# A graph stage's start: ranks from half of a comparison matrix, first edges on another engine, first transfers in two queues

## The chip, the cores and the metric

The kernel runs as one program on the 8 cores of a Trainium2 chip. Each core computes 2 of the 16 batches with the same instructions; there is no traffic between the cores. The metric is the device time in microseconds of the slowest core, as the median of several executions. TensorE is written PE in the profile, VectorE DVE, ScalarE ACT and GpSimd POOL. SP is the engine that issues most transfers (SyncE), and a name with a q (SPq, ACTq) is that engine's issuing of transfers.

## The reference, cut to what matters

The model is one layer of three parts in a row, each added to its input: a graph attention over sorted neighbourhoods, a causal self-attention with 32 heads, and a mixture of 16 experts with 2 shared ones. All of the change is in the start of the first part:

```python
q = floor((coords - cmin) * (1023 / (cmax - cmin + 1e-6)))      # 512 points, 3 coordinates
keys = [morton(q), morton(q[1,0,2]), hilbert(q), hilbert(q[1,0,2])]
idx  = [argsort(k) for k in keys]                               # stable: a tie goes by position
pos  = min(max(0, i - 5) + arange(10), min(512, i + 6) - 1)     # windows of 10 around i
neigh = feats[idx[pos]]                                         # per method, 512 x 10 x 32
allf = stack([concat(center, neigh - center) per method])[perm] # 256 channels, in float16
# heads of 32 channels: scores, softmax over the 10, product, linear 256 -> 64, convolution,
# instance norm, leaky relu, maximum over the 10; twice, the second time with the first's output
```

The rank of a point in a sorting order is the number of points with a smaller key, plus the number of points before it with an equal key.

## The kernel before

**Stages.** A first block (prepare) computes the features and the sort keys. Then the graph stage, the self-attention and the experts run as one block of five engine programs; each engine's order is that of its code, and semaphores tie the engines to each other. The order within the graph stage is written out by hand.

**Graph stage.** It makes four passes: layer 1 for batches 0 and 1, then layer 2 for both. A pass is 11 steps (STEPS) of 16 blocks of 3 points, so there are 44 steps, in slots 0 to 43 and some more to drain. In slot s the engines do scores(s) on PE, fold(s) and maxima(s) on DVE, shift(s) on POOL, exponentials(s) on ACT, and later parts of earlier steps: scale and expand of s-2, the transposition flip of s-3, the product of s-4, its copy of s-5. What else is to be done once or per pass is hung behind slots by the table in side_tasks (lines 491 to 572).

**Sorting (lines 902 to 982, 1085 to 1123).** There are four sorting orders (methods) per batch. The keys lie as columns, one point per partition, in four tiles of 128 points. PE transposes them into rows, and ACT copies each row into `krow` (row_copy, line 820). compare(b, i) on DVE compares all 512 points with the 128 points of tile i, for each method: greater-than for the columns up to the tile (line 1095), greater-or-equal for those after it (line 1097), and, for the tile's own columns, a separate equality into `tie` (line 1098). ties(b) on POOL keeps of these the half above the diagonal (line 747). count_ranks(b) on PE sums over the partitions by products with a column of ones: five products for each of 16 sums, 80 per batch (lines 954 and 955). ranks(b) copies the sums out of PSUM (line 1103). one_hot(b, j) makes permutation matrices from them (line 1108), and sort(b) multiplies the features by these (line 963). ACT copies the sorted features (sorted_copy, line 831), PE shuffles them (line 982), and ACT writes them into `ext`, with five repeated columns behind (ext_copy, lines 840 and 841).

**Differences and their transfers (lines 665 to 691, 754 to 776).** edges(p) on POOL writes the first six positions and the last two with six small operations (lines 764, 766, 771). differences(q, i) computes neighbour minus centre for one step, in chunks q of four steps; DVE_PIECES names those that DVE does, for chunk 0 the steps 1 and 3. chunk(q, part) on SP waits for the two differences of a part and issues four transfers (line 690), one for each group of 32 partitions, into the area from which the score products read. The first part of chunk 0 waits for the edges too. The chunk is 64 bytes per block and head group wide.

**Order around step 0.** Before slot 0, DVE does compare(0, 0..3), split(0) (the features in three bf16 parts), ranks(0), one_hot(0, 0..3), compare(1, 0) and compare(1, 1), and the differences of steps 1 and 3. Behind slot 0 come compare(1, 2) and compare(1, 3), behind slot 1 split(1), behind slot 2 ranks(1), and behind slots 2 and 3 two one_hot(1, j) each. POOL does ties(0), edges(0), the differences of steps 0 and 2, then slot 0. ACT does its eight row copies, two copies to float16 (ctr16_copy), sorted_copy(0) and ext_copy(0), then slot 0.

**After the graph stage.** Line 1202 writes its output x1. Only then does SP ask for the weights of the next groups (line 1331), as their memory is taken until then.

## Time and profile before

| what | us |
|---|---|
| three runs | 399.95, 401.0, 413.1 (median 401.0) |
| the profiled execution's own time | 399.24 |
| its span on core 0, the slowest | 397.4 |
| spans of the other cores | 384.3 to 395.6 |
| PE busy | 283.4 (71%) |
| DVE busy | 243.4 (61%) |
| POOL busy | 148.9 (37%) |
| ACT busy | 130.2 (33%) |

The profile page lists busy time per engine, and the span in forty slices of 9.9 us: in the slices from 50 to 99 us PE's busy share is three to six tenths. Its list of the chain that ended last follows the work back from the last instruction, at each step to what released it. A share of 37% of this chain is PE, 16% issuing by SP, 15% DVE. A high busy share does not say that an engine bounds a stage; the rows of single stretches do. The granted clock is PE's clock as a share of 2.4 GHz.

### The profile page before, as it was taken

How to read it: one execution, taken by the hardware profiler on the slowest of the kernel's cores; microseconds unless marked ns; L12 is line 12 of the kernel's file. 1: busy time of each engine (PE TensorE's matmuls, PEld its weight loads, DVE VectorE, ACT ScalarE, POOL GpSimd, SP SyncE). 2: the span in 40 equal slices, each digit the busy share in tenths (PEclk: the TensorE clock that was granted, in tenths of full speed). 3: DMA queues.
4: the chain of work that ended last, by engine and by line, in shares of the span. 5: the costliest groups of instructions: out<-in, count | busy, mean ns of one | idle time of the engine just before them, and what ended most of it. 6: DMA issues, size and time to landing. Idle time of an engine off the chain costs nothing.

```text
span 397.4 us, 12854 instructions; the slowest of 8 cores (384.3 to 397.4 us)
## 1 busy us (share of the span) xinstructions
PE 283.4 (71%) x5192; PEld 209.6 (53%) x5192; DVE 243.4 (61%) x852; ACT 130.2 (33%) x393; POOL 148.9 (37%) x293
## 2 busy tenths in 40 slices
PE   0020533446879987899969979619999999659965
PEld 0020521344668775688756969605566766426431
DVE  6998988499758887787774796551332243236101
ACT  0910501102535543666654745500211111102101
POOL 0570414465599655795376753222000000000000
PEclk9999958556896998699989996856999999968988
DMA  3378000425057511751058889939699999999960
GB/s 31 25 212 251 5 2 0 54 34 63 2 79 113 96 36 15 112 65 19 4 76 175 166 187 238 272 117 274 162 273 274 278 292 309 275 270 248 291 186 13
DMA packets 153344, 55.56 MB, mean 140 GB/s; under 512 B 103171, under 2 KB 138223, under 8 KB 153286
## 3 DMA queue, kind: packets, MB, share of 16 engines
q1 hardware_dynamic: 145574, 54.57, 56.6%
q10 hardware_dynamic: 7712, 0.19, 1.2%
q8 instruction: 41, 0.67, 0.8%
q14 instruction: 17, 0.14, 0.1%
HBM read 48.70 MB, written 0.26 MB: 123 GB/s over the span
## 4 chain that ended last, share of the span: by engine, by line
PE 37%; SPq 16%; DVE 15%; POOL 9%; issue 6%; DMA 5%; ACT 3%; POOLq 0%; DVEq 0%; ACTq 0%
PE ps_qk L1472 6%; SPq L1393 5%; SPq L690 4%; SPq L1392 4%; PE ps_v L1492 3%; PE ps_acc L1532 2%; DVE ring L1108 2%; DVE ring L1095 2%; POOL dif L670 2%; PE ps_t L963 2%; PE ps_acc L1062 2%; PE ps_v L1062 2%; DMA ring<-L_ffn_ew 2%; SPq L1391 2%; POOL pn L798 2%
## 5 line engine op out<-in xcount | busy, mean ns | idle before, releaser
L798 POOL TENSOR_TENSOR pn<-e,oz 128x480 f32<-128x480 f32 x44 | 45.0, 1022 | 3.5
L785 POOL TENSOR_TENSOR e<-fs,mx 128x160 f32<-128x160 f32 x44 | 20.9, 475 | 42.7 <-DVE mx L1211 42.6
L870 ACT ACTIVATE e<-e 128x160 f32<-128x160 f32 x44 | 14.8, 336 | 61.3 <-POOL e L785 61.3
L1226 DVE STREAM_TRANSPOSE pt<-pn 128x512 f32<-128x512 f32 x44 | 30.8, 700 | 6.4 <-POOL pn L798 4.5
L1720 POOL MEMSET e_mhalf<- 64x1 f32 x1 | 0.1, 97 | 81.2 <-DVE x L1663 81.2
L1040 PE MATMUL ps_pt<-wc,ring 128*128 128x32 f16 (+1 forms) x352 | 25.3, 191 | 0.2 <-issue 0.2
L1039 PE MATMUL ps_o<-wc,ring 128*128 128x32 f16 (+1 forms) x352 | 25.3, 192 | 0.0
L1040 PE MATMUL ps_o<-wc,ring 128*128 128x32 f16 (+1 forms) x352 | 25.3, 192 | 0.0
L1039 PE MATMUL ps_pt<-wc,ring 128*128 128x32 f16 (+1 forms) x352 | 25.2, 191 | 0.0
L1472 PE MATMUL ps_qk<-ring,a_hT 128*64 128x256 f32 x192 | 24.8, 416 | 0.5 <-ACT a_hT L1588 0.5
L1207 DVE TENSOR_REDUCE fs<-ps_qk 128x160 f32<-128x480 f32 x22 | 14.3, 652 | 17.3 <-PE ps_qk L1029 17.1
L865 ACT ACTIVATE ys<-ps_pt 128x512 f32<-128x512 f32 x27 | 15.9, 589 | 24.2 <-PE ps_pt L1040 24.1
L1039 PEld LDWEIGHTS ps_o<-wc,ring 128*128 128x128 f16 x352 | 22.2, 102 | 0.0
L1040 PEld LDWEIGHTS ps_o<-wc,ring 128*128 128x128 f16 x352 | 22.2, 102 | 0.0
L1040 PEld LDWEIGHTS ps_pt<-wc,ring 128*128 128x128 f16 x352 | 22.0, 101 | 0.0
L1039 PEld LDWEIGHTS ps_pt<-wc,ring 128*128 128x128 f16 x352 | 21.8, 101 | 0.3 <-issue 0.3
L1630 DVE COPY a_raw<-ps_qk 128x512 f32<-128x512 f32 x8 | 5.5, 692 | 26.5 <-PE ps_qk L1472 26.5
L1472 PEld LDWEIGHTS ps_qk<-ring,a_hT 128*64 128x64 f32 x192 | 16.8, 151 | 8.7 <-issue 4.5
L1207 DVE TENSOR_REDUCE fs<-ps_s 128x160 f32<-128x480 f32 x22 | 14.2, 647 | 11.5 <-PE ps_s L1029 11.5
L1027 PE MATMUL ps_qk<-off,ind 128*128 128x512 bf16 x22 | 9.8, 444 | 12.5 <-DMA ring<-ring_vo 12.5
L1575 ACT ACTIVATE a_v<-ps_v 128x256 f32<-128x256 f32 x8 | 3.1, 384 | 45.7 <-PE ps_v L1492 45.7
L963 PE MATMUL ps_t<-ring,ring_vo 128*32 128x512 bf16 x192 | 15.4, 445 | 3.5 <-DVE ring L1108 1.6
(374 smaller groups left out, 815.0 us busy)
## 6 DMA issues: line engine op xcount, KB each, us to landing
ring<-L_attn_wkv SPq DMA_DIRECT2D x48, 256.0 KB, 6.0
ring<-L_ffn_ew SPq DMA_DIRECT2D x48, 256.0 KB, 6.4
ring<-L_attn_wq SPq DMA_DIRECT2D x24, 256.0 KB, 5.3
ring<-L_attn_wo SPq DMA_DIRECT2D x24, 256.0 KB, 6.3
ring<-ring_vo SPq DMA_DIRECT2D x40, 64.0 KB, 2.5
ring<-dif SPq DMA_DIRECT2D x40, 64.0 KB, 3.5
ring_qk<-L_attn_wq SPq DMA_DIRECT2D x8, 256.0 KB, 5.3
ring_qk<-L_attn_wkv SPq DMA_DIRECT2D x8, 256.0 KB
```

Of the source, the lines that this page charges most:

```text
L690: sp.dma_start(area[q % AREAS][rows, lo * GB:hi * GB, h, :], dif[q // CHUNKS % B][rows, (first + lo) * GB:(first + hi) * GB, :]).then_inc( ...
L785: pool.tensor_tensor(e[:, x % 3, :, :], fs[:, x % 2, :, :], mx[:, x % 2, :].unsqueeze(2).to_broadcast([P, GB, K]), ALU.subtract).then_inc( ...
L798: pool.tensor_tensor(pn[:, x % 2, :, 0:PB * K].rearrange("p u (i k) -> p u i k", i=PB), e[:, x % 3, :, :].unsqueeze(2).to_broadcast([P, GB ...
L865: act.activation(ys[x % len(ys)][:, u * k:(u + 1) * k, 0:O], ps_y[n % 2][:, :].rearrange("p (u o) -> p u o", u=k), ACT.Copy).then_inc(S["y ...
L963: last = pe.matmul(ps_b[C * q:C * q + C, :], ft3[:, j, part, :], perm[:, p % B, c, j, :], start=j == part == 0, stop=j == NC - 1 and part ...
L1039: pe.matmul(at, bd, keep["wc"][l][:, 1, 0, :], start=True, stop=False)
L1040: last = pe.matmul(at, bd, keep["wc"][l][:, 1, 1, :], start=False, stop=True)
L1062: last = pe.matmul(bank[cg * O:cg * O + O, jj * 30:jj * 30 + 30], ys[x % len(ys)][:, u, 0:O], pt[:, x % 2, u * 32:u * 32 + 30], start=Fals ...
L1207: dve.tensor_reduce(out=fs[:, x % 2, :, :], in_=sv, axis=AX.X, op=ALU.max).then_inc(S["scores_folded"], 1)
L1226: dve.transpose(pt[:, x % 2, :], pn[:, x % 2, :, :].rearrange("p u c -> p (u c)")).then_inc(S["pt_ready"], 1)
L1393: sp.dma_start(dst[:, 2 * N:3 * N], w3).then_inc(sem, 16)
L1472: last = pe.matmul(ps_qk[half * TOK:(half + 1) * TOK, w * (HC // 2):(w + 1) * (HC // 2)], hT[:, k, :], in_slot(late, r, w * WM + k * HC + ...
```

## The change

The comparison matrix of a batch becomes triangular. compare(b, i) makes one comparison per method, greater-or-equal for the columns from its own tile on. diagonal(b, i) on POOL clears, in the tile's own 128 columns, what is not above the diagonal. A point's rank is then the column sum over the tiles up to its own (PE, 40 products per batch in place of 80, ordered by tile), plus the number of points behind it (`behind`, written once by POOL), less the row sum of its own row, which ACT makes with an accumulating activation per method and tile (row_sums). One small DVE operation per tile puts the three together at the head of one_hot.

The first edges move from POOL to DVE (first_edges). Of the first four transfers, two are issued by ACT (first_chunk). compare(1, 2) and compare(1, 3) move from behind slot 0 to ahead of it, with their masks on POOL. Row sums of batch 1 stand on ACT ahead of slot 0 (tiles 0 and 1) and behind slots 0 and 1 (tiles 2 and 3). ACT's last two row copies move behind the row sums of batch 0.

```diff
-    put("dve", 0, "compare", 1, 2)
-    put("dve", 0, "compare", 1, 3)
+    put("act", 0, "row_sums", 1, 2)
+    put("act", 1, "row_sums", 1, 3)
     put("pe", 1, "count_ranks", 1)
-    put("dve", 2, "ranks", 1)
...
-            for h in range(GH):
+            for h in range(GH // 2 if q == part == 0 else GH):
...
+        def diagonal(b, i):
+            pool.wait_ge(S["compared"], NC * b + i + 1)
+            t = perm[:, b, :, i, i * P:(i + 1) * P]
+            pool.affine_select(out=t, in_=t, compare_op=ALU.is_gt, fill=0.0, base=0, pattern=[[0, METHODS], [1, P]],
+                               channel_multiplier=-1).then_inc(S["diagonal_ready"], 1)
...
-        ties(0)
-        edges(0)
+        for i in range(NC):
+            diagonal(0, i)
+        diagonal(1, 0)
+        diagonal(1, 1)
+        pool.wait_ge(S["ext_ready"], 1)
         for i in range(pieces(0)):
             if i not in DVE_PIECES[0]:
                 differences(0, i)
+        diagonal(1, 2)
+        diagonal(1, 3)
...
+        def row_sums(b, i):
+            act.wait_ge(S["compared"], NC * b + i + 1)
+            act.wait_ge(S["diagonal_ready"], NC * b + i + 1)
+            if b or i:
+                act.wait_ge(S["row_summed"], NC * b + i)
+            for c in range(METHODS):
+                last = act.activation(unused[:, c * N:c * N + N - i * P], perm[:, b, c, i, i * P:N], ACT.Identity,
+                                      accum_out=later[:, b, c, i:i + 1])
+            last.then_inc(S["row_summed"], 1)
+
+        def first_chunk():
+            act.wait_ge(S["edges_done"], 1)
+            act.wait_ge(S["dif_ready"], pieces_of(0, PART - 1, False))
+            act.wait_ge(S["dve_dif_ready"], pieces_of(0, PART - 1, True))
+            for h in range(GH // 2, GH):
+                rows = slice(32 * h, 32 * h + 32)
+                act.dma_start(area[0][rows, 0:PART * GB, h, :], dif[0][rows, 0:PART * GB, :]).then_inc(chunk_ready[0][0], 16)
...
-        for b in range(B):
-            for c in range(METHODS):
-                row_copy(b, c)
+        for c in range(METHODS):
+            row_copy(0, c)
+        row_copy(1, 0)
+        row_copy(1, 1)
+        for i in range(NC):
+            row_sums(0, i)
+        row_copy(1, 2)
+        row_copy(1, 3)
...
         ext_copy(0)
+        first_chunk()
+        row_sums(1, 0)
+        row_sums(1, 1)
...
+            for j in range(NC):
+                pe.wait_ge(S["compared"], NC * b + j + 1)
+                pe.wait_ge(S["diagonal_ready"], NC * b + j + 1)
+                for c in range(METHODS):
+                    at = ps_h[1][:, c * NC + j:c * NC + j + 1]
+                    for i in range(j + 1):
+                        last = pe.matmul(at, perm[:, b, c, i, j * P:(j + 1) * P], ones[:, :], start=i == 0, stop=i == j)
             last.then_inc(S["counted"], 1)
...
+                last = dve.tensor_scalar(out=perm[:, b, c, i, i * P:N], in0=krow[:, b, c, i * P:N], scalar1=keep["keys"][:, i, c, b:b + 1],
+                                         scalar2=None, op0=ALU.is_ge)
             last.then_inc(S["compared"], 1)
...
+        def one_hot(b, j):
+
             dve.wait_ge(S["counted"], b + 1)
...
+            dve.wait_ge(S["row_summed"], NC * b + j + 1)
+            counts = ps_h[1][:, 0:METHODS * NC].rearrange("p (m j) -> p m j", m=METHODS)[:, :, j]
+            dve.scalar_tensor_tensor(out=rank[:, b, :, j], in0=counts, scalar=behind[:, j:j + 1], in1=later[:, b, :, j],
+                                     op0=ALU.add, op1=ALU.subtract).then_inc(S["ranks_ready"], 1)
+            dve.wait_ge(S["ranks_ready"], NC * b + j + 1)
...
-        ranks(0)
         for j in range(NC):
             one_hot(0, j)
-        for i in range(2):
-            compare(1, i)
+        compare(1, 0)
+        compare(1, 1)
+        first_edges()
         for i in DVE_PIECES[0]:
             differences(0, i)
+        compare(1, 2)
+        compare(1, 3)
```

first_edges holds the same six subtractions as edges, on DVE, ahead of the differences of steps 1 and 3. The buffer `tie` becomes `unused`, which takes the activations' outputs that nobody reads.

## Rows read from the trace of the kernel before

**Rows 1.** Stretches: length, busy of PE PEld DVE ACT POOL, PEclk, DMA share, GB/s.
```profile
69.30:74.00 4.70, 0.00 (x0) 0.00 (x0) 0.00 (x0) 0.00 (x0) 0.96 (x1) 0.50 0.53 64
74.00:106.00 32.00, 21.38 (x540) 15.85 (x541) 27.70 (x69) 7.28 (x21) 18.67 (x27) 0.67 0.31 38
...
135.00:260.00 125.00, 106.13 (x2761) 89.53 (x2757) 92.52 (x261) 69.35 (x225) 72.26 (x121) 0.90 0.57 117
...
266.00:380.00 114.00, 97.84 (x779) 62.34 (x779) 37.21 (x130) 18.48 (x48) 4.32 (x20) 0.91 0.94 264
```
**Rows 2.** Chain that ended last, up to step 0: start us, us, what.
```profile
63.94 0.60 ACT ext L840
...
69.36 0.73 SPq L690
...
71.55 2.45 DMA ring<-ring_vo
74.04 0.61 PE ps_qk L1027
```

**Rows 3.** VectorE in order of time, steps 0 to 6: start us, us, instruction, idle before.
```profile
75.11 0.66 DVE L1207 TENSOR_REDUCE fs<-ps_qk 128x160 f32<-128x480 f32 x1 [7.06 <-PE ps_qk L1029]
...
84.22 0.64 DVE L1207 TENSOR_REDUCE fs<-ps_s 128x160 f32<-128x480 f32 x1
...
90.37 4.22 DVE L1108 TENSOR_SCALAR ring<-iota,rank 128x512 bf16<-128x512 f16 x8
...
101.21 0.59 DVE L1207 TENSOR_REDUCE fs<-ps_s 128x160 f32<-128x480 f32 x1
...
105.84 0.66 DVE L1207 TENSOR_REDUCE fs<-ps_qk 128x160 f32<-128x480 f32 x1 [2.71 <-PE ps_qk L1029]
```

**Rows 4.** All engines in order of time, at the graph stage's end.
```profile
265.63 0.68 DVE L1202 TENSOR_TENSOR x<-h,x_rows 32x512 f32<-32x512 f32 x1
266.34 2.03 SPq L1331 DMA_DIRECT2D ring<-L_attn_wq  x4
```

**Rows 5.** VectorE in order of time, before step 0.
```profile
43.13 0.29 DVE L1095 TENSOR_SCALAR ring<-ring_qk,keycols 128x128 bf16<-128x128 f32 x1
...
50.86 0.72 DVE L1098 TENSOR_SCALAR tie<-ring_qk,keycols 128x128 bf16<-128x128 f32 x1
51.51 0.47 DVE L1095 TENSOR_SCALAR ring<-ring_qk,keycols 128x512 bf16<-128x512 f32 x1
...
53.28 0.28 DVE L1118 COPY ring_vo<-ps_r 128x128 f32<-128x128 f32 x1
...
56.50 0.17 DVE L1103 COPY rank<-ps_t 128x16 f32<-128x16 f32 x1 [1.19 <-PE ps_t L955]
56.72 4.29 DVE L1108 TENSOR_SCALAR ring<-iota,rank 128x512 bf16<-128x512 f16 x16
...
63.81 0.34 DVE L1095 TENSOR_SCALAR ring<-ring_qk,keycols 128x256 bf16<-128x256 f32 x1
```

**Rows 6.** GpSimd in order of time, before step 0 and behind slot 6.
```profile
53.43 0.63 POOL L747 TENSOR_SCALAR_AFFINE_SELECT tie<-tie 128x512 bf16<-128x512 bf16 x1 [1.92 <-DVE tie L1098]
...
66.07 2.34 POOL L771 TENSOR_TENSOR ring_vo<-ext,ctr 128x4 f16<-128x4 f32 x4
68.36 1.90 POOL L670 TENSOR_TENSOR ring_vo<-ext,ctr 128x420 f16<-128x420 f32 x2
...
108.24 0.65 POOL L771 TENSOR_TENSOR dif<-ext,ctr 128x4 f16<-128x4 f32 x4
```

**Rows 7.** ScalarE in order of time: a row copy, an accumulating activation, its read.
```profile
44.00 0.60 ACT L820 ACTIVATE ring_qk<-ps_acc 128x512 f32<-128x512 f32 x1
...
101.96 0.30 ACT L882 ACTIVATE sq<-hs 128x120 f32<-128x120 f32 x1
102.17 0.19 ACT L882 ACTIVATION_READ_ACCUMULATOR sq<-hs 128x1 f32 x1
102.27 0.58 ACT L865 ACTIVATE ys<-ps_o 128x512 f32<-128x512 f32 x1
```

More of the change, by code:

```diff
@@ L581, in cross_attention @@
     krow = late["ring"][KEYS_SLOT][0][:, :].rearrange("p (b c n) -> p b c n", b=B, c=METHODS)
-    tie = m.sb("tie", [P, NC, METHODS, P], BF16)
+    unused = m.sb("unused", [P, METHODS * N], BF16)
     rank = m.sb("rank", [P, B, METHODS, NC])
+    later = m.sb("later", [P, B, METHODS, NC])
+    behind = m.sb("behind", [P, NC])
     perm = late["ring"][PERM_SLOT][0][:, :].bitcast(BF16).rearrange("p (b c i n) -> p b c i n", b=B, c=METHODS, i=NC)
@@ L726, in gpsimd_program @@
         pool.memset(ones[:, :], 1.0)
+        pool.iota(behind[:, :], pattern=[[-P, NC]], base=N - 1, channel_multiplier=-1, allow_small_or_imprecise_dtypes=True)
         for b in range(B):
@@ L740, in gpsimd_program @@
             pool.wait_ge(S["zero_ready"], h + 1)
-        def ties(b):
-            for i in range(NC):
-                pool.wait_ge(S["compared"], NC * b + i + 1)
-                t = tie[:, i, :, :]
-                pool.affine_select(out=t, in_=t, compare_op=ALU.is_gt, fill=0.0, base=0, pattern=[[0, METHODS], [1, P]],
-                                   channel_multiplier=-1).then_inc(S["ties_ready"], 1)
+        def diagonal(b, i):
[3 more added lines that the diff above has]
+                               channel_multiplier=-1).then_inc(S["diagonal_ready"], 1)
         def norms(p):
@@ L814, in gpsimd_program @@
             for task in AT["pool"].get(s, ()):
-                {"norms": norms, "ties": ties, "edges": edges, "differences": differences, "norm3": norm3}[task[0]](*task[1:])
+                {"norms": norms, "edges": edges, "differences": differences, "norm3": norm3}[task[0]](*task[1:])
     def scalar_program(act):
@@ L899, in scalar_program @@
             for task in AT["act"].get(s, ()):
-                {"sorted_copy": sorted_copy, "ext_copy": ext_copy, "raw_copy": raw_copy, "ctr16_copy": ctr16_copy}[task[0]](*task[1:])
+                {"sorted_copy": sorted_copy, "ext_copy": ext_copy, "raw_copy": raw_copy, "ctr16_copy": ctr16_copy,
+                 "row_sums": row_sums}[task[0]](*task[1:])
     def tensor_program(pe):
@@ L943, in count_ranks @@
         def count_ranks(b):
-            if b:
-                pe.wait_ge(S["sorted_copied"], b)
-            for c in range(METHODS):
-                for j in range(NC):
-                    at = ps_b[:, c * NC + j:c * NC + j + 1]
-                    for i in range(NC):
-                        if c == j == 0:
-                            pe.wait_ge(S["compared"], NC * b + i + 1)
-                            pe.wait_ge(S["ties_ready"], NC * b + i + 1)
-                        pe.matmul(at, perm[:, b, c, i, j * P:(j + 1) * P], ones[:, :], start=i == 0, stop=False)
-                    last = pe.matmul(at, tie[:, j, c, :], ones[:, :], start=False, stop=True)
+            if b == 0:
+                pe.wait_ge(S["rows_ready"], len(KBANKS))
+            for j in range(NC):
[5 more added lines that the diff above has]
+                        last = pe.matmul(at, perm[:, b, c, i, j * P:(j + 1) * P], ones[:, :], start=i == 0, stop=i == j)
             last.then_inc(S["counted"], 1)
@@ L1085, in compare @@
         def compare(b, i):
-            if b and i == 0:
-                dve.wait_ge(S["counted"], b)
             for c in range(METHODS):
@@ L1152, in leaky, with first_edges @@
             dve.wait_ge(S["ext_ready"], p + 1)
+        def first_edges():
+            full, rest = N // PB, N % PB
+            c3 = ctr[0][:, :].rearrange("p (j i) -> p j i", i=PB)
+            d4 = dif[0][:, :, 0:PB * K].rearrange("p j (i k) -> p j i k", i=PB)
+            dve.wait_ge(S["ext_ready"], 1)
+            dve.tensor_tensor(d4[:, 0:2], window(ext[0], 5, [[0, 2], [0, PB], [1, K]]),
+                              c3[:, 0:2].unsqueeze(3).to_broadcast([P, 2, PB, K]), ALU.subtract).then_inc(S["edges_written"], 1)
+            dve.tensor_tensor(d4[:, full, 0:rest], window(ext[0], full * PB, [[1, rest], [1, K]]),
+                              c3[:, full, 0:rest].unsqueeze(2).to_broadcast([P, rest, K]), ALU.subtract)
+            dve.wait_ge(S["edges_written"], 1)
+            for i in range(4):
+                w = K - 6 - i
+                last = dve.tensor_tensor(d4[:, i // PB, i % PB, 6 + i:K], ext[0][:, 10 + i:11 + i].to_broadcast([P, w]),
+                                         ctr[0][:, i:i + 1].to_broadcast([P, w]), ALU.subtract)
+            last.then_inc(S["edges_done"], 1)
         def differences(q, i):
@@ L1260, in vector_program @@
             for task in AT["dve"].get(s, ()):
-                {"ranks": ranks, "one_hot": one_hot, "split": split, "split_tile": split_tile, "centre": centre, "leaky": leaky, "sum_up": sum_up, "variances": variances,
-                 "compare": compare, "differences": differences, "variance3": variance3, "output": output}[task[0]](*task[1:])
+                {"one_hot": one_hot, "split": split, "split_tile": split_tile, "centre": centre, "leaky": leaky, "sum_up": sum_up, "variances": variances,
+                 "differences": differences, "variance3": variance3, "output": output}[task[0]](*task[1:])
         dve.wait_ge(late["x1_ready"], B)
```

16 lines of the change are left out of this document (2 added, 14 removed).

## The prediction

> **What bounds the kernel now.** I read the busy time by stretch first, then the chain that ended last, then the order of VectorE (DVE) around the graph stage's first steps. Before step 0 nothing overlaps well: from 69.30 to 74.00 us TensorE, VectorE and ScalarE do nothing at all while the first transfers run, and from 74 to 106 VectorE is busy 27.70 of 32 us [rows 1]. From 135 to 260 TensorE is the busiest engine (106.13 of 125 us) and from 266 to 380 the transfer engines are 94% busy [rows 1]. The chain runs through the copy of the sorted rows into the extended tile (63.94), the first transfer's issue (69.36) and its landing (71.55 plus 2.45) to the first score product at 74.04 [rows 2]. Step 0 is folded at 75.11, step 1 only at 84.22, step 5 at 101.21, step 6 at 105.84 [rows 3]; the graph stage's last output is written at 265.63, and only then are the next weights asked for, at 266.34 [rows 4]. So the last 131 us are set by when the graph stage ends, and that by when its 44 steps get going. All later waits are on semaphores of the steps themselves, so what the start gains is expected at the end, one for one.
>
> **Batch 0, comparisons to sorted columns.** The change keeps 4 of 12 comparisons in each of three tiles and 4 of 8 in the last: 44 instructions become 16, of 512, 384, 256 and 128 columns. An instruction holds VectorE for its duration less 0.07 to 0.08 us (50.86 to 51.51 is 0.65 for a duration of 0.72 [rows 5]), so from durations 0.47, 0.34 and, less what the crowded one has too much, 0.27 to 0.29 [rows 5] the pitches are 0.39, 0.33 (between its neighbours), 0.26 and 0.19. The first tile stays bound by ScalarE's row copies, whose last lets VectorE start at 43.13 [rows 5]; it ends at 43.5. The others cost 4 x (0.33 + 0.26 + 0.19) = 3.1 us. GpSimd's masking meets them as before, and an instruction that meets it takes 0.72 instead [rows 5]: three times 0.45 more. End 47.95, where the split starts at 53.28 now [rows 5]. The split keeps its 2 us and a contended 0.3 (to 50.2). The masking after the last tile (0.63 [rows 6]) and 16 of now 40 products (80 products and the rank copy fit in the 2.7 us from 54.06 to 56.72 [rows 5, 6], so 16 cost about 0.5) end at 49.3, hidden by the split; without it they would cost nothing either until 50.2. Then 16 one-hot comparisons, 4.29 us [rows 5], and four small rank operations instead of one, each 0.22 as the copy at 56.50 costs up to the first one-hot [rows 5]. End 55.3 instead of 61.0: **gain 5.7**.
>
> ScalarE now carries the row sums on this path: 16 activations with an accumulator read each, behind six row copies (the sixth starts at 44.00, free at 44.6 [rows 7]). A 120-column activation costs 0.21 until the next start and 0.30 in full, a read 0.10 and 0.19, a 512-column one 0.60 in full, so 0.51 by the same overlap [rows 7]. With the widths between read off a straight line, the sum is 4 x (0.61 + 0.51 + 0.41 + 0.31) = 7.4 to 4 x (0.79 + 0.69 + 0.59 + 0.49) = 10.2 us, so 52.0 to 54.8, plus three waits on itself of 0.1. The last one-hot group asks for the last sum at 54.1. I take 8 us, near the overlapped end, as the rows' starts follow each other that way, which is hidden by 1.2; the far end would cost 1.0. Row copies 7 and 8 and two copies of 0.58 stand behind it, 2.1 us, ready about when the sorted columns are (56.4); the far end again costs 1.
>
> **From sorted columns to first transfer.** One-hots to extended rows is unchanged work (61.0 to 64.6). The comparisons of batch 1, tiles 0 and 1, cost 4 x (0.39 + 0.33) + 0.45 = 3.3 us in that gap on VectorE, to 58.6, where the rows are ready at 58.9: covered. Their two maskings stand ahead of GpSimd's first difference and end near 59.2, a loss of up to 0.3. The edges leave GpSimd, where four of the six cost 2.34 us beside VectorE's work and 0.65 without it, and the differences start at 68.36 [rows 6]. On VectorE six small operations come to about 0.9, then one difference, 0.6, while GpSimd does the other one of 0.95 [rows 6] at the same time. If they overlap, 1.5 us; if they take turns, 2.9 with the maskings. I take 2.3 against 4.76 now (64.60 to 69.36 [rows 2]): **gain 2.4** (1.8 to 3.2). The row shows turns being taken (2.34 for work of 0.65 [rows 6]). The Trainium skill, "SBUF — State Buffer", section "Who interferes with whom", has it that a VectorE tensor_tensor with both inputs in SBUF contends with GpSimd's reads and that the loser waits out the whole instruction; by that rule alone this term would be 1.8.
>
> **Two queues.** Four transfers stand in a row at 0.7 us each from 69.36, the last lands at 74.0 [rows 2]. With two in each queue the second starts 0.7 after the first and lands 2.45 later: 3.2 instead of 4.64, **gain 1.4**; transfer engines are 53% busy there [rows 1], so at the low end half of it, 0.7, is lost to sharing. The Trainium skill, "DMA: Bandwidth & Descriptors", section "Issuing engines are not separate DMA queues", speaks against it: both queues feed the same engines and only the time to initiate is saved, usually small beside the transfer. By that the term would be near 0. Behind ScalarE's two issues (1.3 us) and their wait stand row sums 0 and 1 of batch 1 (4.3 to 5.9 us), then the first steps' copy and exponentials. Step 0 then starts at 74.04 - 9.5 = 64.5, and the first exponentials, due 2.8 after it at 67.3, come at about 68.1: nobody is late, because VectorE reads them only after step 1's fold and maximum (69.0). At the far end 1 us.
>
> **Steps 0 to 5.** Comparisons and masks of tiles 2 and 3 (nearly all of the 9.1 us between the folds of steps 0 and 1, less that fold and its maximum [rows 3]) leave slot 0 for the idle stretch, where they cost 4 x (0.26 + 0.19) + 0.9 = 2.7 us between about 62 and 64.7, and step 0's fold is at 65.6: covered, but without slack. What is late next is step 1's own score product: it follows step 0's and a transposition on TensorE, 3.7 us after step 0 starts, so VectorE idles 1.6 and step 1's fold moves from 9.1 after step 0's to 2.65: gain 6.5, less 0.75 for four rank operations instead of one copy: **gain 5.7**. The one-hots take 4.22 for eight beside GpSimd, where 16 take 4.29 alone [rows 3, 5]; if that contention thins out, up to 2 us more; if GpSimd, with three differences moved no later but shifted earlier only with the steps, holds the maxima's shift back, 2 less. Row sums 2 and 3 (2.8 to 4.3 us) now lie between ScalarE's copies; they are due at slot 2. The wait of 2.71 before step 6 [rows 3] stays as it is. GpSimd's other work per step is unchanged, so from step 6 on everything is shifted.
>
> **Sum.** 5.7 + 2.4 + 1.4 + 5.7 = 15.2 us. The far ends are 1 + 1 less on the row sums, 0.6 + 0.7 + 1 less at the edges, queues and exponentials and 2 less in the steps, so 9 to 10; above, 0.8 + 2 more, 18. The profiled execution took 399.24 us (span 397.4 and 1.8 around it), 1.8 under the median shown and 0.7 under the lowest of the three runs. 399.24 - 15.2 = 384.0; I take **384 us**, by itself 381 to 390. A measurement here tells about 2% from no change: below 393.0 or above 409.0.
>
> **Rivals.**
> 1. *The row sums become the bound.* If an activation with a read costs twice my value, the first chain is 16 us and ends at 60.9, the one-hots at 62: the 5.7 of batch 0 is gone, and batch 1's delay the first exponentials by 3 more. 15.2 - 5.7 - 3 = 6.5: 392.7. For it: no such row from bf16 with an accumulator exists before. Against: activations and reads of steady length in [rows 7]. Chance 0.08.
> 2. *The gain is taken back downstream.* The stretch from 135 to 260 has TensorE at a mean clock of 0.90 and transfers at 0.57 [rows 1]; if chunk transfers or weights that come in beside them meet earlier steps at a worse moment, some 8 of 15 us stay: 391, range 388 to 398. Against: every wait there hangs on steps. Chance 0.13.
> 3. *Slower.* TensorE's granted clock falls in that same stretch. It is between the levels 1.2 and 2.4 GHz now (0.90 of full on average, 0.50 while TensorE waits for the first transfer [rows 1]). At a mean of 0.70, 106.13 x (0.90 / 0.70 - 1) = 30 us come on top, net +15: 414. It decides from a mean of 0.79, where 15 are lost. For it: the longest run shown was 413.1. Against: the change removes TensorE's idle time, adds none. Chance 0.11, of which 0.07 over 409.
> 4. *The comparisons are not hidden.* If VectorE and GpSimd taking turns push tiles 2 and 3 past the landing, they delay step 0 by what they cost, 2.7, and the shift behind it by 1: 388. It lies in my own range; against it stands the 0.9 us that I find between their end and step 0's fold. Chance 0.10.
>
> **Chances.** My forecast 0.58. Faster by over 2%: 0.58 and rival 4's 0.10, 0.05 of rival 1 and 0.07 of rival 2, 0.80. Within 2%: their other 0.03 and 0.06 and 0.04 of milder falls of the clock, 0.13. Slower: 0.07. The range is 378 to 394: the upper bound of the gain and 3 us of scatter between runs below, most of rivals 1 and 2 above.
>
> **What would show it.** In the changed profile: the last comparison of batch 0 at 48, the last one-hot of it at 55.3 with no wait for ScalarE; row sums of 8 us; under 2.9 us between extended rows and first issue; two transfer queues starting together and the first score product near 64.5; step 1's fold under 3 us after step 0's; step 6 near 90.6; the graph stage's output near 250.4 and weights asked for right behind. Wrong would be: VectorE idle until ScalarE's sums, a first landing over 4 us after the issue, or a stretch between step 6 and the output longer than its 160 us.

## The result, and the profile after

The changed kernel takes 387.8 us in the median of four runs (384.55 to 399.56), the kernel before 400.5 beside it; the ratio is 0.970, with a 95% interval of 0.965 to 0.975. Timed again on another chip (run e10 below) it was 0.974, 0.968 to 0.979. The profiled execution took 384.55 us: span 382.8 on core 6, the slowest, where before it was 397.4 on core 0. Busy times are 271.4 us for PE, 232.7 for DVE, 145.6 for ACT and 146.1 for POOL.

Stretches of the changed kernel on core 6, with the columns of [rows 1]:

```profile
61.70:66.30 4.60, 0.00 (x0) 0.00 (x0) 2.74 (x9) 2.68 (x9) 1.34 (x2) 0.50 0.72 73
66.40:94.00 27.60, 17.99 (x503) 14.43 (x510) 21.37 (x52) 11.90 (x46) 15.72 (x23) 0.72 0.35 42
125.00:249.00 124.00, 99.44 (x2679) 86.61 (x2702) 90.88 (x256) 69.13 (x224) 71.89 (x120) 0.92 0.54 114
```

While the first transfers run, VectorE and ScalarE are no longer idle: comparisons and row sums of batch 1 lie there now. But the stretch without TensorE is 4.6 us long, as it was in [rows 1] (4.7), although the work was split over two queues. Steps 0 to 6 take 27.6 us instead of 32.

The chain of waits of the changed kernel, which answers to [rows 2]:

```profile
57.73 0.60 ACT ext L862
...
61.67 0.72 SPq L688
...
62.45 3.94 DMA ring<-ring_vo
...
66.84 0.63 PE ps_qk L1058 x16
```

The extended rows are ready at 58.40, the issue is at 61.67 (3.3 us later, not 4.8), and here the first transfer of the row is the one that lands last, after 3.94 us. In [rows 2] the last of four took 2.45. VectorE in order of time, which answers to [rows 3] and [rows 5]:

```profile
43.01 4.77 DVE L1119 TENSOR_SCALAR ring<-ring_qk,keycols 128x512 bf16<-128x512 f32 x13 [0.36 <-ACT ring_qk L823]
...
49.66 0.22 DVE L1128 SCALAR_TENSOR_TENSOR rank<-ps_acc,behind,later 128x4 f32<-128x4 f32 x1
...
53.84 1.14 DVE L1132 TENSOR_SCALAR ring<-iota,rank 128x512 bf16<-128x512 f16 x4
54.90 2.98 DVE L1119 TENSOR_SCALAR ring<-ring_qk,keycols 128x512 bf16<-128x512 f32 x8
58.43 0.60 DVE L1184 TENSOR_TENSOR ring_vo<-ext,ctr 128x60 f16<-128x60 f32 x1 [0.55 <-ACT ext L863]
58.95 0.93 DVE L1186 TENSOR_TENSOR ring_vo<-ext,ctr 128x20 f16<-128x20 f32 x1
59.81 1.20 DVE L1191 TENSOR_TENSOR ring_vo<-ext,ctr 128x4 f16<-128x4 f32 x4
...
62.06 2.37 DVE L1119 TENSOR_SCALAR ring<-ring_qk,keycols 128x256 bf16<-128x256 f32 x8
67.51 0.66 DVE L1248 TENSOR_REDUCE fs<-ps_qk 128x160 f32<-128x480 f32 x1 [3.08 <-PE ps_qk L1058]
...
70.15 0.66 DVE L1248 TENSOR_REDUCE fs<-ps_s 128x160 f32<-128x480 f32 x1 [1.63 <-PE ps_s L1058]
...
72.56 1.02 DVE L1144 TENSOR_TENSOR ring_vo<-ring_vo 128x128 f32<-128x128 f32 x1
73.61 0.94 DVE L1145 CAST ring_vo<-ring_vo 128x128 bf16<-128x128 f32 x1
...
74.91 0.95 DVE L1147 CAST ring_vo<-ring_vo 128x128 bf16<-128x128 f32 x1
...
93.60 0.66 DVE L1248 TENSOR_REDUCE fs<-ps_qk 128x160 f32<-128x480 f32 x1 [2.70 <-PE ps_qk L1058]
```

The 13 comparisons end at 47.8, the last one-hot group at 54.9. The six edge operations take from 58.43 to 60.93. Comparisons of tiles 2 and 3 end at 64.4, ahead of the landing, with 3.08 us of idle time behind them. The folds of steps 0, 1 and 6 are at 67.51, 70.15 and 93.60; the rows from 72.56 to 74.91 belong to the split of batch 1. ScalarE's first and last sums of batch 0, the row copy behind them and its two transfers:

```profile
44.58 0.62 ACT L832 ACTIVATE unused<-ring 128x512 bf16<-128x512 bf16 x1
...
52.20 0.29 ACT L832 ACTIVATE unused<-ring 128x128 bf16<-128x128 bf16 x1
...
52.49 0.57 ACT L823 ACTIVATE ring_qk<-ps_qk 128x512 f32<-128x512 f32 x1
...
61.68 1.70 ACTq L842 DMA_DIRECT2D ring<-ring_vo  x2
```

The end of the graph stage on core 6, which answers to [rows 4]:

```profile
255.10 0.68 DVE L1243 TENSOR_TENSOR x<-h,x_rows 32x512 f32<-32x512 f32 x1
255.81 2.03 SPq L1374 DMA_DIRECT2D ring<-L_attn_wq  x4
```

All eight cores are needed to read the first of these rows, the output of the graph stage. At step 6 seven of them agree within 0.4 us and one is 0.8 behind; at the output they lie between 247.05 and 255.10 (before: 257.83 and 265.63). So from here on times are means over the eight cores, from one profiled execution of each kernel (a step's time is that of its fold):

| kernel | step 0 | step 6 | step 38 | step 43 | output |
|---|---|---|---|---|---|
| before | 75.39 | 106.15 | 226.72 | 245.37 | 262.27 |
| changed | 67.78 | 93.88 | 214.31 | 233.06 | 251.10 |
| e1 one queue | 67.42 | 93.50 | 215.59 | 234.28 | 253.14 |
| e2 edges on GpSimd | 68.40 | 93.50 | 214.55 | 233.87 | 251.96 |
| e3 comparisons late | 67.69 | 95.94 | 215.42 | 234.67 | 253.38 |
| e4 next part waits | 67.42 | 93.50 | 214.59 | 233.87 | 251.94 |
| e5 edges alone | 66.96 | 93.05 | 213.32 | 233.42 | 251.64 |
| e6 step 0 alone | 65.55 | 91.64 | 211.62 | 232.13 | 250.76 |
| e7 ranks only | 67.52 | 94.84 | 214.81 | 234.06 | 253.03 |
| e8 light chunk | 67.76 | 92.08 | 213.28 | 232.11 | 250.29 |
| e9 step 0 alone, edges alone | 65.28 | 91.37 | 211.87 | 231.95 | 250.86 |
| e10 changed, again | 67.69 | 93.85 | 216.26 | 234.54 | 252.52 |
| e11 six weights behind | 65.35 | 91.44 | 213.11 | 231.55 | 250.41 |
| e12 ten weights behind | 65.27 | 91.36 | 213.36 | 231.94 | 251.23 |

Step 6 comes 12.3 us earlier, not 15.2. The output comes 11.2 earlier, and from the output to the end the cores take 127.1 us in the mean instead of 130.9. That last difference is not shown to be the change's: the other kernels here, e10 left aside, take 127.5 to 131.0. In some executions the cores of one die are some per cent longer at a lower granted clock (e10's profile is one, with 0.84 on cores 4 and 5 where the others show 0.87 to 0.91, so only its times up to step 6 are used); the medians contain such executions, the ratios leave them out.

### The profile page after: what moved, and what is told of

Read it like the earlier page. It is cut to its first block, busy times and chain, and to the rows that moved or that the text cites. A ratio compares the mean times of both kernels' runs of the same rounds, so it can differ in the third digit from the quotient of the medians.

```text
span 382.8 us, 12681 instructions; the slowest of 8 cores (372.3 to 382.8 us)
## 1 busy us (share of the span) xinstructions
PE 271.4 (71%) x5069; PEld 204.7 (53%) x5112; DVE 232.7 (61%) x808; ACT 145.6 (38%) x457; POOL 146.1 (38%) x288
## 4 chain that ended last, share of the span: by engine, by line
SPq 32%; PE 24%; DVE 12%; issue 8%; POOL 7%; DMA 5%; ACT 2%; POOLq 0%; ACTq 0%; DVEq 0%
SPq L1376 10%; SPq L1436 5%; SPq L1435 5%; SPq L688 4%; SPq L1374 3%; DVE ring L1132 3%; SPq L1434 2%; PE ps_acc L1091 2%; POOL dif L668 2%; DMA ring<-ring_vo 2%; POOL pn L796 2%; SPq L1394 2%; PE ps_qk L1058 2%; DMA ring<-dif 2%; PE ps_v L1091 2%
## 5 line engine op out<-in xcount | busy, mean ns | idle before, releaser
L1515 PE MATMUL ps_qk<-ring,a_hT 128*64 128x256 f32 x192 | 23.5, 400 | 0.5 <-ACT a_hT L1631 0.5
L1058 PE MATMUL ps_qk<-ring_vo,ring 128*128 128x32 f16 x192 | 7.0, 179 | 16.9 <-DMA ring<-ring_vo 15.3
L668 POOL TENSOR_TENSOR dif<-ext,ctr 128x480 f16<-128x480 f32 (+2 forms) x18 | 17.5, 988 | 0.0
```

Source lines behind the costliest of these rows:

```text
L668: return eng.tensor_tensor(dif[b][:, lo:hi, 0:PB * K].rearrange("p j (i k) -> p j i k", i=PB), window(ext[b], lo * PB, [[PB, hi - lo], [1, ...
L1515: last = pe.matmul(ps_qk[half * TOK:(half + 1) * TOK, w * (HC // 2):(w + 1) * (HC // 2)], hT[:, k, :], in_slot(late, r, w * WM + k * HC + ...
```

## Experiments

The columns up to step 6 repeat to a few hundredths (93.88 and 93.85 for the same kernel, and e9, e11 and e12, which are equal up to there, show 91.36 to 91.44); they decide the first eight runs. A single total doesn't: nearly equal kernels lie between 384.5 and 392 us.

**The second queue.** e1 issues all four first transfers from SyncE.

```diff
-            for h in range(GH // 2 if q == part == 0 else GH):
+            for h in range(GH):
...
-        first_chunk()
```

> Only the second queue is undone: SyncE issues all four first transfers. In the changed kernel they land 4.72 us after the issue (61.67 to 66.39), where one queue took 4.68 before. Theory (the transfers, not their issue, set the landing, because they share the same engines or are pushed by the next four): the landing stays within 0.3 us of 4.7 and the fold of step 0 at 67.5. Rival (issue does count, something else eats the gain): the landing takes 5.4 to 6.1 and step 0's fold moves to 68.2 or later.

Measured: from first issue to step 0's fold 5.67 to 5.75 us, with two queues 5.82 to 5.96. Step 6 is 0.4 us earlier with one queue (388.67 us profiled, 398.79 in the second run). The chain of e1, core 0:

```profile
61.70 0.73 SPq L688
62.48 0.66 SPq L688
63.18 0.67 SPq L688
63.89 2.44 DMA ring<-ring_vo
```

The chain steps back from the last landing, at 66.33, through the issues. With two queues the last landing was 66.39. So the last of the four lands about 4.7 us after the first issue, in whichever queues they stand: the gain of the step is nothing.

e4 keeps the two queues and holds back the transfers of steps 2 and 3 until the first four have landed, to see whether those that follow take the engines.

```diff
+            if (q, part) == (0, 1):
+                sp.wait_ge(chunk_ready[0][0], 16 * GH)
```

> The changed kernel, with SyncE's next four transfers (steps 2 and 3) held until the first four have landed. They are not due before 75. Theory A (these four, issued from 63.1 on in the one queue, delay ScalarE's half of the first four): the landing shrinks from 4.72 to 3.2 to 3.8 us and step 0's fold comes at 66.0 to 66.6. Theory B (the four first transfers together fill their engines): the landing stays at 4.5 to 4.7, the fold at 67.3 to 67.5.

Measured: issue to fold 5.62 to 5.68, step 6 at 93.50. The chain of e4, core 0:

```profile
61.70 0.73 SPq L690
62.48 3.72 DMA ring<-ring_vo
```

The transfer takes 3.72 us even with nothing behind it, against 3.94. The followers cost 0.2 us, which is what two queues lose against e1; the four transfers by themselves set the time.

e6 asks whether it is their size: step 0's blocks go first, in four transfers of half the size, then step 1's. The first four no longer wait for VectorE's difference, which belongs to step 1.

```diff
-            sp.wait_ge(S["dve_dif_ready"], pieces_of(q, hi - 1, True))
+            if q or part:
+                sp.wait_ge(S["dve_dif_ready"], pieces_of(q, hi - 1, True))
...
+            if q == part == 0:
+                for h in range(GH // 2):
+                    rows = slice(32 * h, 32 * h + 32)
+                    sp.dma_start(area[0][rows, 0:GB, h, :], dif[0][rows, 0:GB, :]).then_inc(S["first_ready"], 16)
+                lo = 1
+                sp.wait_ge(S["dve_dif_ready"], pieces_of(0, PART - 1, True))
+            for h in range(GH):
...
-            act.wait_ge(S["dve_dif_ready"], pieces_of(0, PART - 1, True))
...
-                act.dma_start(area[0][rows, 0:PART * GB, h, :], dif[0][rows, 0:PART * GB, :]).then_inc(chunk_ready[0][0], 16)
+                act.dma_start(area[0][rows, 0:GB, h, :], dif[0][rows, 0:GB, :]).then_inc(S["first_ready"], 16)
...
+            if x == 0:
+                pe.wait_ge(S["first_ready"], 16 * GH)
```

> The changed kernel, with the first transfers cut in two by step: four of half size for step 0, two in each queue, sent once edges and GpSimd's difference are there, then four of half size for step 1 in SyncE's queue. Theory (the four first transfers fill their engines, so bytes and packets set the landing): half the packets land about 1.5 to 2 us sooner, step 0's fold comes 4.2 to 4.6 us after the issue in place of 5.9, at about 65, and step 1's within 3.3 us of it. Rival (a fixed latency sets the landing): fold 5.5 us or more after the issue.

Measured: issue to fold 4.22 to 4.44, step 0 at 65.55 and step 6 at 91.64, 2.2 us ahead of the changed kernel. Step 1's fold stays 2.64 behind step 0's, so its own blocks are not late. 389.1 us in the one execution. The chain of e6, core 0:

```profile
61.39 0.72 SPq L690
62.16 2.33 DMA ring<-ring_vo
```

Half the bytes land after 2.33 us instead of 3.94, 3.1 us after the first issue instead of 4.7. This is the experiment that shows what bounds the landing: the size of the transfers. It halves the bytes and the number of 64-byte pieces alike, so which of the two counts is not shown. The landing is 1.6 of the 2.2 us; the rest is the first issue, 2.2 to 2.65 us behind the extended rows instead of 2.86 to 3.28, as it no longer waits for VectorE's difference.

**The edges.** e2 puts the six operations back on GpSimd and leaves the rest.

```diff
-        pool.wait_ge(S["ext_ready"], 1)
+        edges(0)
...
-        first_edges()
+        dve.wait_ge(S["ext_ready"], 1)
```

> Only the first edges are undone: they go back to GpSimd, ahead of its differences. In the changed kernel extended rows to first issue take 3.24 us. Theory (edges and GpSimd's difference take turns on VectorE as on GpSimd, but VectorE is quicker at small operations): GpSimd's edges alone, with VectorE's two differences of 1.2 us beside them, take about 2.5, then its own difference 0.95: 3.5 to 3.8, step 0's fold at 67.8 to 68.1. Rival (the move is worth the 2.4 predicted, and the comparisons that left account for nothing): 4.6 or more, fold at 69 or later.

Measured: extended rows to first issue 3.4 to 3.9 us (2.86 to 3.28 with the edges on VectorE), step 0 at 68.40, 0.6 later (67.8 to 68.1 was expected). But step 6 is at 93.50, 0.4 earlier (387.52 us). GpSimd in order of time in e2, core 0:

```profile
59.09 0.29 POOL L762 TENSOR_TENSOR ring_vo<-ext,ctr 128x60 f16<-128x60 f32 x1
59.34 0.63 POOL L764 TENSOR_TENSOR ring_vo<-ext,ctr 128x20 f16<-128x20 f32 x1
59.93 1.39 POOL L769 TENSOR_TENSOR ring_vo<-ext,ctr 128x4 f16<-128x4 f32 x4
61.27 2.02 POOL L668 TENSOR_TENSOR ring_vo<-ext,ctr 128x420 f16<-128x420 f32 x2
```

The four small ones take 1.39 us beside VectorE here, 2.34 in [rows 6]. What was gained back between steps 0 and 6 is the split of batch 1, which met GpSimd's differences for 3.2 us in e2 and for 4.0 in the changed kernel, by the phase in which the two engines meet: from step 1's fold to step 4's it is 15.95 us in e2 and 16.95 in the changed kernel. That it is the phase is read from the rows, not tested by itself.

In e5 GpSimd's first difference waits until VectorE's edges are done.

```diff
         pool.wait_ge(S["ext_ready"], 1)
+        pool.wait_ge(S["edges_done"], 1)
```

> The changed kernel, with GpSimd's first difference held until VectorE's edges are done. There the six small operations took 2.5 to 3.0 us beside GpSimd, the last four 1.20. Theory (they take turns: each waits for whole GpSimd instructions): alone the six take 0.9 to 1.2 us, and although GpSimd starts its difference later, extended rows to first issue shrinks from 2.9 to 3.3 to 2.2 to 2.7. Rival (small operations are slow by themselves on VectorE): the six stay at 2 us or more, and the issue moves out to 4 us.

VectorE in order of time in e5, core 0:

```profile
59.10 0.22 DVE L1185 TENSOR_TENSOR ring_vo<-ext,ctr 128x60 f16<-128x60 f32 x1 [1.18 <-ACT ext L864]
59.24 0.17 DVE L1187 TENSOR_TENSOR ring_vo<-ext,ctr 128x20 f16<-128x20 f32 x1
59.36 0.38 DVE L1192 TENSOR_TENSOR ring_vo<-ext,ctr 128x4 f16<-128x4 f32 x4
59.65 1.95 DVE L668 TENSOR_TENSOR ring_vo<-ext,ctr 128x480 f16<-128x480 f32 x2
```

The same six operations take 0.55 us to the next start, against 2.50 beside GpSimd (58.43 to 60.93 above, where the first of them also waits out a mask; 2.09 on core 0 of the changed kernel, where it doesn't). The differences behind them now pay, 1.95 for two instead of 1.21, so extended rows to issue is 2.1 to 2.5 and step 6 is at 93.05: 0.8 us is kept (386.55 us).

**The steps.** e3 puts the comparisons and masks of tiles 2 and 3 back behind slot 0.

```diff
+    put("dve", 0, "compare", 1, 2)
+    put("dve", 0, "compare", 1, 3)
...
+            if (q, i) == (1, 1):
+                put("pool", s, "diagonal", 1, 2)
+                put("pool", s, "diagonal", 1, 3)
```

> Only the place of comparisons and masks of tiles 2 and 3 of batch 1 is undone: behind step 0 again. Theory (they were hidden in the idle stretch and cost slot 0 now): the fold of step 0 stays at 67.5, step 1's fold comes 3.5 to 4.5 us after it in place of 2.64, and step 6's fold 27 to 28.5 after it in place of 26.1. Rival (the halved comparisons fit into the wait for step 1's scores): step 6's fold stays within 0.5 of 26.1.

VectorE in order of time in e3, core 0:

```profile
67.56 0.66 DVE L1251 TENSOR_REDUCE fs<-ps_qk 128x160 f32<-128x480 f32 x1 [5.37 <-PE ps_qk L1061]
...
68.48 4.06 DVE L1122 TENSOR_SCALAR ring<-ring_qk,keycols 128x256 bf16<-128x256 f32 x8
72.46 0.64 DVE L1251 TENSOR_REDUCE fs<-ps_s 128x160 f32<-128x480 f32 x1
```

The eight comparisons take 4.06 us beside GpSimd and 2.37 in the idle stretch. Step 1's fold is 4.90 behind step 0's instead of 2.64 (3.5 to 4.5 was expected), step 6 at 95.94: the move is worth 2.1 us (386.5 us).

e7 undoes all three: one queue, edges on GpSimd, comparisons late. What is left of the change is the triangular matrix with its sums.

> The kernel before with the triangular ranks alone: edges on GpSimd, one queue, comparisons and masks of tiles 2 and 3 behind step 0. If the three other parts are worth what undoing each showed at step 6 (queue -0.2, edges -0.4, comparisons 2.2), step 6's fold comes at 95.2 to 95.8 against 93.6 to 93.9 in the changed kernel and 106.0 before, and the time is within 0.5% of the changed kernel's 0.97 of before. Rival (the parts only pay together, as predicted with 2.4, 1.4 and part of 5.7): step 6's fold at 98 or later and a ratio of 0.98.

Measured: step 6 at 94.84, so this alone gives 11.3 of the 12.3 us; the time is 390.0 us in the median (386.44 to 396.62), the ratio 0.971 (0.959 to 0.982). Extended rows to first issue is 2.9 to 3.4 us (mean 3.2) although GpSimd does the edges, against 4.8 in [rows 2] and a mean of 3.9 over the eight cores of the kernel before. Of the shorter way to the first issue, then, the larger part belongs to the lighter comparisons, not to the edges' move.

e8 leaves out the differences of steps 8 to 10 on GpSimd, which run beside the split and the one-hots of batch 1; their blocks are cleared once at the start instead, so these steps work on cleared blocks.

```diff
+            if q == 2:
+                pool.memset(nil[:, i:i + 1], 0.0).then_inc(S["dif_ready"], 1)
+                return
...
```

> The changed kernel without the differences of steps 8 to 10 of batch 0 (three of GpSimd's five behind slots 1 and 2 become writes of one element; these steps' results are wrong). Theory (GpSimd's differences block VectorE's split and one-hots for their own length): fold of step 1 to fold of step 4 shrinks from 16.9 us by 2 to 3, to 14 to 15. Rival (VectorE's slow instructions there are slow for another reason): it stays within 0.5 of 16.9.

Measured: from step 1's fold to step 4's 15.2 us instead of 16.9, step 6 at 92.08, 1.8 us earlier (389.71 us). So GpSimd's share in those steps is real, and smaller than the 2 to 3 us expected.

**Both gains together.** e9 joins e6 and e5; e10 is the changed kernel on the same chip.

> The changed kernel with both edits that gained at step 6: step 0's blocks are transferred by themselves first, and GpSimd waits for VectorE's edges before its first difference. Theory: the gains lie in series (the edges end 0.7 us after the extended rows instead of 2.1, GpSimd's difference takes 0.95 more, and the transfer of half the bytes lands 1.5 us sooner), but GpSimd's difference now starts only behind the edges, so of the 0.7 us about half is kept: extended rows to first issue 1.9 to 2.1 us, issue to step 0's fold 4.2 to 4.4, step 6's fold 2.4 to 2.7 us earlier than in the changed kernel (91.0 to 91.4). Rival: GpSimd alone on the path makes the first issue as late as in the run with step 0's blocks alone (2.2 to 2.65 us) or later, and step 6 at 91.6 or more. For the time both say about 385 us, between 382 and 388: some 2.5 us is under 1%, and it counts only if the interval against the kernel before moves from 0.965-0.975 by as much.

> The changed kernel itself on the same chip, beside the other of this call, to compare the two without the difference between chips. Expected: step 6's fold at 93.3 to 93.9 us on every core, output of the graph stage between 247 and 256 us with the same order of cores as in its first profile if the scatter belongs to the program and its core, another order if it is chance of the execution; 387 us (385 to 390), 2 to 3 us above the other kernel.

Measured: e9 has extended rows to issue at 2.1 to 2.5 us (1.9 to 2.1 was expected), issue to fold 4.20 to 4.41 and step 6 at 91.37, 2.5 us ahead of e10; the order of cores at the output is another one in e10 than in the first profile (252.25, 253.80, 251.66, 250.16 on cores 0 to 3, where it was 252.88, 248.93, 254.90, 248.31). The times are 388.74 us (ratio 0.968, 0.962 to 0.973) and 391.16 (0.974, 0.968 to 0.979). The intervals overlap.

The table shows where e9's lead goes. At step 38 it still is 2.4 us ahead of the changed kernel, at step 43 only 1.1: these five steps took 17.8 us on four cores, 18.9 to 25.3 on the others. TensorE, in order of time, and two stretches of e9 on core 0:

```profile
224.79 0.64 PE L1068 MATMUL ps_s<-dif,ring 128*128 128x32 f16 x16 [4.75 <-DMA ring<-dif]
```

```profile
217.50:222.50 5.00, 1.98 (x56) 1.64 (x52) 4.86 (x11) 3.15 (x12) 3.43 (x6) 1.00 0.38 47
222.50:230.00 7.50, 4.87 (x95) 4.88 (x98) 3.02 (x8) 2.01 (x6) 1.73 (x3) 0.53 0.98 224
```

Step 41's score product waits 4.75 us for its chunk transfer, and behind this idle stretch TensorE's granted clock is 0.53 of 2.4 GHz, near its lower level of 1.2, for 7.5 us. SyncE's queue on the same core:

```profile
208.61 1.14 SPq L1386 DMA_DIRECT2D ring<-L_attn_wkv  x2
209.78 3.78 SPq L1386 DMA_DIRECT2D ring<-L_attn_wo  x4
213.67 6.99 SPq L695 DMA_DIRECT2D ring<-dif  x4
```

Six weight pieces of 256 KB stand ahead of the four chunk transfers, whose issue then takes 7 us. In the changed kernel seven cores wait there too, 0.2 to 2.1 us. e11 issues those six pieces behind the chunk transfers, e12 all ten.

```diff
-FREED = {(0, 1): perms[:6], (1, 0): perms[6:10], (1, 1): perms[10:], (2, 0): values[:4], (2, 1): values[4:]}
+FREED = {(0, 1): perms[:6], (1, 0): perms[6:10], (2, 0): perms[10:] + values[:4], (2, 1): values[4:]}
```

> On the run with step 0's blocks alone and the edges ahead: six of the 256 KB weight pieces that stand in SyncE's queue ahead of the last chunk's first transfer (the one that step 41's score product waits for, for 4.8 us on core 0 of that run) are issued behind it. Theory D (the graph stage's lead is lost there: the transfer is issued behind weights and lands at 224 us whatever the lead, and TensorE's clock falls to 0.53 of full behind the wait): the transfer is issued 2 to 3 us earlier, steps 38 to 43 take 17.8 us on nearly all cores where that run had 17.8 to 25.3 (mean 20.1), and the mean time of the graph stage's output is 1.5 to 2.5 us earlier (248.4 to 249.4 against 250.9). Rival: the loss is chance of the clock and the transfers' time does not set it; steps 38 to 43 keep a mean of 20 us. For the total: if the last stage is bound by bytes, weights that come later give the gain back, 388 to 389 us as in that run; if by the graph stage's end, 386 to 387.

> The same with all ten pieces that stand between the last pass's first chunk and its last moved behind the last chunk's first transfer. Theory D: no wait for a chunk transfer is left in steps 38 to 43, 17.8 us on all cores, the output at a mean of 248 to 249 us. The weights ahead of the output come up to 8 us of transfer time later, of which the idle share of the engines between 222 and 250 us can take some 4: the total is then 386 to 390 us. Rival as before: no change of the 20 us, and the total slower by up to 4 us, 389 to 393.

SyncE's queue and one stretch of e11, core 0:

```profile
208.33 7.92 SPq L695 DMA_DIRECT2D ring<-dif  x8
216.36 1.99 SPq L1386 DMA_DIRECT2D ring<-L_attn_wkv  x2
```

```profile
222.50:230.00 7.50, 5.38 (x144) 4.82 (x146) 7.29 (x18) 4.12 (x14) 3.90 (x7) 1.00 0.93 264
```

No core waits for a chunk transfer in steps 38 to 43 in either kernel, core 0's clock stays at 1.00 there, and the five steps take 18.4 and 18.6 us in the mean instead of 20.1. The wait was where theory D put it. How much of the time hangs on it is less sure: one execution of each was profiled, the changed kernel took 18.75 with its short waits, and core 4 of e11 took 20.8 without such a wait, with a granted clock of 0.57 from 228 to 236. Yet the output comes at 250.41 and 251.23, not at 248 to 249, since in these two executions steps 6 to 38 took 121.7 and 122.0 us, which took 120.5 in e9. The largest difference of this kind, between two cores of e8's execution, stands beside the granted clock. The first row is core 4, which took 135.6 us from step 6 to step 43, the second core 5, which took 148.3; both waited 2.9 to 3.7 us for each of the same two transfers:

```profile
92.00:211.00 119.00, 100.31 (x2998) 87.02 (x3026) 90.15 (x256) 66.90 (x231) 85.40 (x141) 0.93 0.46 80
92.00:211.00 119.00, 103.59 (x2782) 82.98 (x2778) 84.30 (x238) 60.70 (x210) 77.77 (x130) 0.83 0.45 76
```

The totals are 387.56 us (ratio 0.971, 0.965 to 0.976) and 388.4 (0.972, 0.967 to 0.977). None of e9, e11 and e12 is shown to beat the changed kernel: their lead at step 6 of 2.5 us is 0.6%, and the intervals are 1% wide.

## Why the prediction was right, and where it was not

The forecast was 384 us with a range of its own from 381 to 390; 387.8 was measured, and the profiled execution took 384.55. That this one lies so near 384 is partly chance: its steps gave less than the sum said and its last stage took 3.8 us less than the one it is compared with. The ratio of 0.970 is 12.0 us of 400.5; step 6 shows 12.3 and the output 11.2, where the sum said 15.2. On the core that was profiled the output came at 255.10, not near 250.4. Of the signs of being wrong that were named, one came: the first landing is 4.7 us behind the issue, over 4. The stretch from step 6 to the output is a second, narrowly: 157.2 us in the mean, before 156.1.

**Batch 0** came as worked out. The comparisons end at 47.8 (predicted 47.95), the one-hots at 54.9 (55.3), the extended rows are ready at 58.3 to 59.5 (58.9). ScalarE's sums run from 44.58 to 52.49, 7.9 us (8), in the overlapped way: a sum of 512 columns with its read holds the engine 0.62 (44.58 to 45.20, of an activation of 0.62 and a read of 0.19), where the sum had 0.61. No one-hot waits for them. Rival 1 is out.

**From sorted columns to the first issue** the term of 2.4 was too high. It had 2.3 us between extended rows and issue; 2.86 to 3.28 were measured, a gain of 1.5 to 1.9 against core 0 of the kernel before. The mis-sized part is the six edge operations, about 0.9 in the sum and 2.1 to 2.5 in the trace, as GpSimd's differences run beside them; e5 measured 0.55 without that. The rule of the Trainium skill, "SBUF — State Buffer", section "Who interferes with whom", had made this term 1.8, and the trace of core 0 agrees with it better than with mine. I had let the two engines overlap in part because I set VectorE's part low; the row [rows 6], 2.34 for work of 0.65, had shown the price of a small operation beside a large one, and this price moved with the operations to the other engine. And e2 shows that even this gain isn't there at step 6.

The term also started from a row that holds for one core only. In the kernel before, the sort's products ran at a granted clock of 0.67 on core 0 (first row, all 48 products within it) and of 0.50 on core 1 (second row, 40 products):

```profile
58.00:62.10 4.10, 4.07 (x48) 1.61 (x48) 4.10 (x17) 0.00 (x0) 0.00 (x0) 0.67 0.01 2
58.00:62.10 4.10, 4.07 (x40) 1.74 (x44) 4.10 (x17) 0.00 (x0) 0.00 (x0) 0.50 0.01 2
```

On core 0 the extended rows were ready at 64.60 and the first issue followed 4.76 us later; on the seven others the rows came at 65.60 to 66.71 and the issue 3.8 later. In the mean over the cores the change brings the extended rows 6.9 us earlier, shortens the way from there to the issue by 0.8 (3.93 to 3.13), lengthens issue to fold by 0.1 and saves 4.7 in the steps: 12.3. So how the gain up to the first issue splits between the first two terms depends on the core; together they gave 7.7 of the 8.1 us predicted.

**Two queues**: this step failed. The sum had 1.4 us (0.7 at the low end), and the second queue gives nothing, by step 6 a loss of 0.4. I read the 4.64 us of [rows 2] as three issues of 0.7 and one transfer of 2.45. But the transfers share the engines: started together they take 3.94, and half of the bytes 2.33 (e6). The Trainium skill, "DMA: Bandwidth & Descriptors", section "Issuing engines are not separate DMA queues", has it that both queues feed the same engines and only the time to initiate is saved; the trace agrees, and here even that was not seen. The share of 53% in [rows 1] was no sign of room to use: in the changed kernel's stretch it is 0.72, and the landing is no earlier.

**Steps 0 to 5**: gain 4.6 us, predicted 5.7. Step 1's fold is 2.64 behind step 0's (2.65), and the four rank operations cost about what they were given. The missing 1.0 is the split of batch 1, from 3.15 us to 4.12 with its wait: three of its six operations now take about 1 us beside GpSimd's work, where two did before (its last one now meets GpSimd's product of 1.01 us, which before began behind it). The sum had taken this contention over unchanged; e8 shows its size, 1.8 us in these steps.

Together, with core 0 before against core 6 after: 0.7 at the edges, 1.5 at the queues and 1.0 in the split are 3.2, and batch 0 gives 0.2 more than predicted; 15.2 less 3.0 is 12.2, and 12.3 was measured.

**Rival 4** (comparisons not hidden) is out: VectorE is idle for 3.08 us ahead of step 0's fold, as the landing is later than forecast. **Rival 3** is out: the clock of the long stretch is 0.92 on core 6, was 0.90 on core 0, and lies between 0.88 and 0.94 on all cores. **Rival 2** (taken back downstream) is small: steps 6 to 43 take 139.2 us in the mean in both kernels (138.7 to 140.8 in the others), but from step 43 to the output the changed one takes 18.0 instead of 16.9. Every other kernel run here takes 18.0 to 19.3 there, so about 1 to 2 us of the gain seem to be given back at that place; the 16.9 is from the one profiled execution of the kernel before. What causes it wasn't tested and stays open. For gains beyond the changed kernel's, the weights ahead of the last chunk are a place where some is lost: e9's wait of 4.75 us is gone in e11. Steps 6 to 38 vary from 119.5 to 122.1 us between executions. Between cores the time goes with the granted clock, as in e8's two rows, more than with the waits for transfers: over the 96 core traces of the changed kernel and its variants, e10 left aside, the time from step 6 to step 43 correlates 0.74 with what the clock lacks to full speed and 0.29 with these waits. Why one core is granted less than another is open.

## What to carry to other kernels

Removing comparisons and products from the path (44 comparisons become 16, 80 products 40) gave 11 of 12 us, and the three rearrangements around it together 1: price work that is removed from its row, and be wary of work that is only moved beside another engine's. The transfers on this path got shorter by their size, not by a second queue: send first what the first step needs. Look at all cores before a term is taken from a row of one. Judge edits of 1 to 2 us by a landmark that repeats to hundredths, and then follow it downstream until it is kept or lost.

## What the runs showed of the hardware

- A small VectorE operation beside GpSimd's subtraction takes several times its own duration: 128x20 elements 0.90 to 0.93 us instead of 0.17, four of 128x4 1.20 instead of 0.38. A mask of 128x512 in bf16 takes 0.63 alone and two took 2.33 beside VectorE's comparisons.
- Four transfers of SBUF to SBUF, 64 KB each, land about 4.7 us after the first issue from one queue or from two; with 32 KB each they come 1.6 us sooner (2.33 for 3.94).
- An idle stretch of 4.75 us of TensorE was followed by 7.5 us at a granted clock of 0.53, and that core took 24.8 us for five steps instead of 17.8 (e9, core 0). The length of the wait alone doesn't tell: in the kernel before, waits of 3.3 to 4.1 us near 205 us stand beside a granted clock of 0.50 from 205 to 212.5 on cores 1, 2, 4 and 7, and one of 3.9 beside 0.93 on core 6.
- The eight cores, with the same instructions, spread by 8 us at one landmark (247.05 to 255.10) where 150 us earlier they agree within 1.2 (93.55 to 94.72).
